# Audio tower on one core: the order of numerator, projection and maxima in the attention steps

## The chip, the cores and the metric

The kernel runs on one core of a Trainium2 chip. The metric is the device time in microseconds of one execution. The core has a tensor engine (TensorE, PE in the rows, its weight loads PEld), a vector engine (VectorE, DVE), a scalar engine (ScalarE, ACT), a general engine (GpSimd, POOL) and a queue engine (SyncE, SP). Each runs its own instructions in order and waits for the others by semaphores.

## What is computed

The input is 64 audio clips of 20,000 samples. Each becomes 125 frames, and from their power spectra, mel energies and logarithms a token of 13 coefficients and a projection to 192 columns. Behind it stand an attention block with random features (12 heads of 16, 64 features each) and a mixer block, both on the normalised tokens, with a residual sum. The attention is:

```python
def softmax_kernel(data, proj, is_query):
    ...
    data_dash = jnp.einsum('bhsd,md->bhsm', data_normalizer * data, proj)
    diag = 0.5 * data_normalizer ** 2 * jnp.sum(data * data, axis=-1, keepdims=True)
    if is_query:
        stab = jnp.max(data_dash, axis=-1, keepdims=True)
    else:
        stab = jnp.max(data_dash, axis=(-2, -1), keepdims=True)
    ...
    return ratio * (jnp.exp(data_dash - diag - stab) + EPS)
...
qp = softmax_kernel(q, proj, is_query=True)
kp = softmax_kernel(k, proj, is_query=False)
k_sum = jnp.sum(kp, axis=2)
d_inv = 1.0 / jnp.einsum('bhsm,bhm->bhs', qp, k_sum)
ctx = jnp.einsum('bhsm,bhsd->bhmd', kp, v)
out = jnp.einsum('bhsm,bhmd,bhs->bhsd', qp, ctx, d_inv)
return out.transpose(0, 2, 1, 3).reshape(B, S, DIM) @ Wo
```

## The kernel before

The kernel has three stages: the tokens, the attention over 64 samples, and the mixer over 64 samples. Attention and mixer are software pipelines written out by hand. A step `t` of the attention handles a different part of a different sample in each of its pieces, and a constant says how many steps a piece lags: Z = 6, KQ = 7, CT = 9, NU = 10, BK = 11, PJ = 13. Each engine has its own function `step(t, k, i)`, whose text order is the engine's instruction order; the loop is unrolled by eight (`j` is the step's number modulo four). `joined` runs steps 0 to 15 straight, steps 16 to 63 in a hardware loop, and then 16 steps in which a step of the attention's tail and one of the mixer's head alternate (`both`); these are called the ramp here. After them the mixer runs alone. Where an engine returns two functions, `step` and `step1`, `both` puts a piece of the mixer between them.

The pieces of a step, by the names that the text below uses:

- dash 0 to 3 (L873, TensorE): the features before the exponential, for queries (0, 1) and keys (2, 3). They alternate between banks 1 and 2. VectorE takes the maximum of each (L1062). A dash waits until the maximum of the dash two before it is out.
- raw (L944, TensorE): the plain queries and keys, into bank 0. ScalarE squares them (sq, L1046), VectorE sums them (dg_all, L1107).
- z (L903) and its copy zT (L1037): the tokens with the offsets, transposed, for the sample six steps back.
- key matmuls (L881), one per half, into banks 3 and 4; ScalarE takes the exponential (kf, L1005) and GpSimd splits it in two (kh L1181, kl L1187).
- query matmuls (L888), three per half, into the same two banks, each half behind the key's exponential of that half; ScalarE takes the exponential (qf, L1010). The key matmul of the next sample waits for the qf of that half.
- ctx (L933): the context of the sample nine steps back; VectorE adds its parts (csqz, L1093) and two DMAs per step move it into place (cbd, L863).
- num (L975): numerators and denominators of two samples, in every second step, into bank 7; ScalarE adds a column sum (csum L1024, nT L1028), back (L912) transposes, VectorE divides (rden L1072, rn L1084).
- rnT (L952): the normalised result of one sample, transposed; ScalarE copies it (L1050). The projection (L989) multiplies it into bank 0, and VectorE adds it to the residual (h, L1114).
- mxT (L918) and stab (L960): two small transposes for the keys' maximum over a group of four samples, in steps with j = 0, with stab and off on VectorE (L1078, L1100).

Before the change num runs in odd steps and back in the even step that follows. The projection and rnT of one sample stand in the same step.

## Time and profile before

| | us |
|---|---|
| median of 3 runs | 630.71 |
| lowest and highest | 629.67, 631.42 |
| the profiled execution | 627.44 |
| its span, first to last instruction | 625.6 |
| TensorE busy in the span | 582.9 (93%) |
| VectorE busy | 509.8 (81%) |
| ScalarE busy | 485.5 (78%) |
| GpSimd busy | 325.6 (52%) |

The profiled execution is 3.3 us below the median of the other runs. The attention's loop (steps 16 to 63) lies between 132.7 and 316.9 us, the ramp ends at about 380 us, and the mixer alone fills the rest. Busy time counts an engine's instructions only; the chain of work that ended last runs over TensorE for 69% of the span.

### The profile page before, as it was taken

The page shows a single profiled execution, that of the slowest core. Times are in us where ns is not written, and L with a number is a line of the kernel's source. Part 1 is how long each engine was busy: PE and PEld are TensorE (multiplying, and loading weights), DVE is VectorE, ACT ScalarE, POOL GpSimd, SP SyncE. Part 2 cuts the span into 40 slices and gives each one's busy share as a digit, 9 for nine tenths or more (in the row PEclk, how much of TensorE's full clock was granted, in tenths as well). Part 3 has the DMA queues.
Part 4 walks back from the last instruction along what each step waited for, and adds up shares of the span by engine and source line. Part 5 has one row for each costly group of instructions (what it writes and reads, how often), then busy time and mean ns, then how long its engine had stood idle before and what let it go on. Part 6 is the DMA issues. An engine that isn't in the chain of part 4 may idle for free.

```text
span 625.6 us, 18614 instructions
## 1 busy us (share of the span) xinstructions
PE 582.9 (93%) x5421; PEld 472.9 (76%) x5421; DVE 509.8 (81%) x1618; ACT 485.5 (78%) x1485; POOL 325.6 (52%) x561
## 2 busy tenths in 40 slices
PE   5898689999999999999999989999999999999986
PEld 2564335677777777777777779998899989999974
DVE  1689878899999999999977788888888888888663
ACT  3889735988888888888897677887777787778763
POOL 2336774987777777777778233333333333333220
PEclk9999855999999999999999999999999999999999
DMA  4430000111111111111111000000000000000011
GB/s 122 123 81 14 5 2 1 18 15 16 14 13 13 13 13 13 13 13 13 14 15 16 8 0 23 25 27 26 25 21 24 25 27 25 25 21 24 26 32 38
DMA packets 71229, 15.23 MB, mean 24 GB/s; under 512 B 61535, under 2 KB 70884, under 8 KB 71176
## 3 DMA queue, kind: packets, MB, share of 16 engines
q1 hardware_dynamic: 70618, 14.49, 11.2%
q8 instruction: 21, 0.34, 0.2%
q14 instruction: 32, 0.26, 0.1%
q10 hardware_dynamic: 558, 0.14, 0.1%
HBM read 5.21 MB, written 6.14 MB: 18 GB/s over the span
## 4 chain that ended last, share of the span: by engine, by line
PE 69%; DVE 7%; ACT 7%; issue 4%; DMA 0%; ACTq 0%; SPq 0%; DVEq 0%
PE bank L1382 8%; PE bank L989 8%; PE bank L873 6%; PE bank L1327 6%; PE bank L1355 6%; PE bank L975 4%; PE bank L1368 3%; PE bank L881 3%; PE bank L1398 3%; PE bank L1399 3%; PE bank L1342 3%; PE bank L888 3%; PE bank L933 3%; PE bank L1310 2%; PE bank L912 2%
## 5 line engine op out<-in xcount | busy, mean ns | idle before, releaser
L1187 POOL TENSOR_TENSOR kl<-kf,kh 125x768 f16<-125x768 f32 x64 | 105.2, 1643 | 9.4 <-POOL kh L1181 0.3
L1005 ACT ACTIVATE kf<-bank,ln 125x384 f32<-125x384 f32 x128 | 75.3, 590 | 22.6 <-PE bank L881 22.3
L1062 DVE TENSOR_REDUCE mxk<-bank 125x6 f32<-125x384 f32 x128 | 67.5, 550 | 20.0 <-PE bank L873 19.8
L1447 ACT ACTIVATE f_prob<-bank,f_nmax 125x125 f32<-125x125 f32 x192 | 67.5, 363 | 7.4 <-DVE f_nmax L1525 6.8
L1181 POOL CAST kh<-kf 125x768 f16<-125x768 f32 x64 | 52.7, 824 | 37.5 <-ACT kf L1005 23.3
L1653 POOL TENSOR_TENSOR f_rstd<-f_vare,neg_half 125x1 f32<-125x1 f32 x64 | 36.9, 577 | 64.5 <-DVE f_vare L1529 64.0
L1062 DVE TENSOR_REDUCE mx_all<-bank 125x384 f32 (+1 forms) x128 | 67.3, 547 | 0.8 <-issue 0.2
L989 PE MATMUL bank<-w_vo,rnT 84*125 84x192 f32 x256 | 55.3, 339 | 10.0 <-ACT rnT L1050 8.5
L989 PEld LDWEIGHTS bank<-w_vo,rnT 84*125 84x125 f32 x256 | 40.5, 187 | 17.8 <-ACT sq L1046 13.2
L873 PE MATMUL bank<-w_q,ysT_all 84*125 84x384 bf16 x128 | 45.8, 364 | 2.2 <-DVE mxk L1062 1.1
L1493 DVE TENSOR_TENSOR h_all<-bank,h_all 125x192 f32 (+1 forms) x64 | 22.7, 355 | 30.2 <-PE bank L1399 29.8
L873 PE MATMUL bank<-w_ke,ysT_all 84*125 84x384 bf16 x128 | 46.6, 374 | 0.0
L888 PE MATMUL bank<-zT,w_qe 120*128 120x125 bf16 x384 | 43.0, 221 | 0.6 <-ACT kf L1005 0.5
L881 PE MATMUL bank<-w_ke,zT 120*125 120x384 bf16 x128 | 42.7, 337 | 0.0
L1436 ACT ACTIVATE f_mixT<-bank 128x375 f32<-128x375 f32 x32 | 15.5, 485 | 32.6 <-PE bank L1345 32.6
L1010 ACT ACTIVATE qf_odd<-bank,ln 128x375 f32<-128x375 f32 x64 | 36.8, 574 | 5.0 <-PE bank L888 3.7
L1355 PE MATMUL bank<-f_wh,f_zTh 128*125 128x224 f32 x128 | 40.6, 317 | 0.0
L1382 PE MATMUL bank<-f_zTh,f_wh 128*128 128x504 f32 x96 | 40.2, 419 | 0.0
L1413 ACT ACTIVATE f_zTh<-bank 128x250 fp32r<-128x250 f32 x64 | 24.4, 381 | 19.2 <-PE bank L1310 18.4
L1046 ACT ACTIVATE sq<-bank 125x384 f32<-125x384 f32 x64 | 31.6, 494 | 9.8 <-PE bank L944 9.8
L1447 ACT ACTIVATION_READ_ACCUMULATOR f_prob<-bank,f_nmax 125x1 f32 x192 | 39.1, 203 | 0.0
L1382 PE MATMUL bank<-f_zTh,f_wl 128*128 128x504 f32 x96 | 38.8, 405 | 0.0
(243 smaller groups left out, 2127.0 us busy)
## 6 DMA issues: line engine op xcount, KB each, us to landing
out<-h_all SPq DMA_DIRECT2D x64, 93.8 KB
xg<-in_x SPq DMA_DIRECT2D x16, 195.3 KB
cbd<-csqz SPq DMA_DIRECT2D x128, 24.0 KB, 1.9
f_w<-in_f_w SPq DMA_DIRECT2D x1, 304.0 KB
f_w<-in_f_w SPq DMA_DIRECT2D x2, 152.0 KB
wqk_a<-in_wq SPq DMA_DIRECT2D x1, 144.0 KB
wqk_a<-in_wk SPq DMA_DIRECT2D x1, 144.0 KB
wv_a<-in_wv SPq DMA_DIRECT2D x1, 144.0 KB
```

The lines of the kernel that those rows point to most:

```text
L873: nc.tensor.matmul(dash_bank(t, c)[0:S, 0:HALF], ysT_all[:, t, :], w[0:KY, (c % 2) * HALF:(c % 2 + 1) * HALF], start=True, stop=True).then ...
L881: nc.tensor.matmul(B_X[half][0:S, 0:HALF], zT[u % 2][:, 1, :], w_ke[:, half * HALF:(half + 1) * HALF], start=True, stop=True).then_inc(p[" ...
L888: last = nc.tensor.matmul(B_X[half][:, n * S:(n + 1) * S], w_qe[:, f:f + 128], zT[u % 2][:, 0, :], start=True, stop=True)
L989: last = nc.tensor.matmul(B_RAW[0:S, 0:DIM], rnT[(j - PJ) % 2][:, n, :], w_vo[:, n, :], start=(n == 0), stop=(n == 1))
L1005: nc.scalar.activation(kf[u % 2][:, half * HALF:(half + 1) * HALF], B_X[half][0:S, 0:HALF], ACT.Exp, bias=ln4[0:S, :]).then_inc(a["ek"], 1)
L1062: nc.vector.reduce_max(mx_all[:, t, c * HH:(c + 1) * HH] if c < 2 else mxk[:, j, (c - 2) * HH:(c - 1) * HH], dash_bank(t, c)[0:S, 0:HALF]. ...
L1181: nc.gpsimd.tensor_copy(kh[(j - KQ) % 2][0:S, :], kf[(j - KQ) % 2][:, :]).then_inc(g["kh"], 1)
L1187: nc.gpsimd.tensor_tensor(kl[(j - KQ) % 2][0:S, :], kf[(j - KQ) % 2][:, :], kh[(j - KQ) % 2][0:S, :], ALU.subtract).then_inc(g["kl"], 1)
L1327: last = nc.tensor.matmul(B_S[0:S, e * S:(e + 1) * S], ql[:, s, :], kr[:, s, :], start=False, stop=(e == NE - 1), skip_group_check=True)
L1355: nc.tensor.matmul(B_V[0:S, 0:DIM + NH], zpart(x, u, s)[:, 0:S], w[:, r, 2 * DIM:FW], start=(k == 0), stop=(k == len(PASSES) - 1), skip_gr ...
L1382: last = nc.tensor.matmul(B_TILE[(n + u) % 2][:, 0:G * SP], w[:, r, n * 128:(n + 1) * 128], zpart(x, u).rearrange("p b s -> p (b s)"), sta ...
L1447: last = nc.scalar.activation(prob[u][:, e, 0:S], B_S[0:S, e * S:(e + 1) * S], ACT.Exp, bias=nmax[u][:, e:e + 1], accum_out=prob[u][:, e, ...
```

## The change

The change touches TensorE, ScalarE and VectorE in the attention; no instruction is added or taken away, and GpSimd's and SyncE's text stays.

- TensorE: num moves from near the end of an odd step (NU = 10) to the beginning of the next, even step (NU = 11), behind the first key matmul. The projection moves from the end of its step into the following one (ATT_SKEW and PJ 14), behind dash0; rnT keeps its lag under the new name RT = 13. z and the second key matmul move behind dash1, back behind ctx, and the first query matmuls, raw and rnT behind dash2. In the ramp the mixer's piece stands behind dash2.
- ScalarE: csum and nT move behind the first key exponential of the step, and the ramp loses its special order of ScalarE.
- VectorE: the sum of squares (dg_all) of a sample moves from the end of its step to the beginning of the next, h behind it; rden and rn move between the third and the fourth maximum.

```diff
-ATT_SKEW, FFN_SKEW = 13, 16
+ATT_SKEW, FFN_SKEW = 14, 16
...
-                def both(b, t):
-                    att1(b, b % 8, b // 8)
-                    att0(b + 1, (b + 1) % 8, (b + 1) // 8)
-                    mix0(t, t % 16, t // 16)
+                def both(b, t):
                     att0(b, b % 8, b // 8)
+                    mix0(t, t % 16, t // 16)
...
-    Z, KQ, CT, NU, BK, PJ = 6, 7, 9, 10, 11, ATT_SKEW
+    Z, KQ, CT, NU, BK, RT, PJ = 6, 7, 9, 11, 11, 13, ATT_SKEW
...
             if there(t - KQ, BATCH):
                 expand_k(t - KQ, j - KQ, 0)
+            b = t - NU
+            if (j - NU) % 2 and there(b, BATCH):
...
+                last.then_inc(p["num"], 1)
             if there(t, BATCH):
                 dash(t, 0)
+            b = t - PJ
+            if there(b, BATCH):
+                pe.wait_ge(a["rnT"], b + 1)
+                pe.wait_ge(a["sq"], t if there(t - 1, BATCH) else BATCH)
...
-                if due(t - PJ):
-                    pe.wait_ge(d["h"], t - PJ)
+                if due(t - PJ + 1):
+                    pe.wait_ge(d["h"], t - PJ + 1)
                 nc.tensor.matmul(B_RAW[0:S, 0:2 * DIM], ysT_all[:, t, :], w_raw[:, :], start=True, stop=True)\
                     .then_inc(p["raw"], 1)
```

TensorE, an even step of the loop without mxT and stab, before: from raw to the projection (the L-numbers are those of the pieces above; REGISTER_ALU and ISA set up counters and waits).

```order
L944 MATMUL bank0<-w_raw,ysT_all 125x384
L950 REGISTER_ALU
L952 MATMUL bank5<-ident,rn0 84x125 x2
L872 REGISTER_ALU
L873 MATMUL bank1<-w_ke,ysT_all 125x384
L885 REGISTER_ALU
L888 MATMUL bank4<-zT1,w_qe 128x125 x3
L872 REGISTER_ALU
L873 MATMUL bank2<-w_ke,ysT_all 125x384
L984 REGISTER_ALU
L985 REGISTER_ALU
L989 MATMUL bank0<-w_vo,rnT1 125x192 x2
```

TensorE, the same stretch after the change (L962 is raw, L970 rnT, L859 a dash, L867 a key matmul, L903 the projection, now of the next step).

```order
L962 MATMUL bank0<-w_raw,ysT_all 125x384
L970 MATMUL bank5<-ident,rn0 84x125 x2
L871 REGISTER_ALU
L874 MATMUL bank4<-zT1,w_qe 128x125 x3
L858 REGISTER_ALU
L859 MATMUL bank2<-w_ke,ysT_all 125x384
L866 ISA
L867 MATMUL bank3<-w_ke,zT0 125x384
L858 ISA
L859 ISA
L859 MATMUL bank1<-w_q0,ysT_all 125x384
L903 MATMUL bank0<-w_vo,rnT1 125x192 x2
```

The projection has moved behind the next step's key matmul and dash, and the dash into bank 1 (dash2) has left the place behind rnT for one ahead of the query matmuls.

TensorE, from an odd to an even step, after the change (L891 is num, L866 to L867 the key matmul into bank 3, L874 the query matmuls into bank 4); before it num stood between the query matmuls into bank 4 and the dash into bank 2.

```order
L874 MATMUL bank4<-zT0,w_qe 128x125 x3
L858 REGISTER_ALU
L859 MATMUL bank2<-w_ke,ysT_all 125x384
L866 ISA
L867 MATMUL bank3<-w_ke,zT1 125x384
L886 ISA
L891 MATMUL bank7<-qf_even1,cbd2 32x126 x6
L891 MATMUL bank7<-qf_odd1,cbd3 32x126 x6
L858 ISA
L859 ISA
L859 MATMUL bank1<-w_q0,ysT_all 125x384
L903 MATMUL bank0<-w_vo,rnT0 125x192 x2
```

num now stands directly behind the key matmul that opens the even step.

ScalarE, an even step: before, csum and nT stand ahead of the first key exponential (kf).

```order
L1023 REGISTER_ALU
L1024 ACTIVATE csum<-bank7 128x3
L1028 ACTIVATE nT<-bank7,csum 128x125 x3
L1004 ISA
L1005 ACTIVATE kf1<-bank3,ln4 125x384
L1036 REGISTER_ALU
L1037 ACTIVATE zT0<-bank5 120x250
```

ScalarE, the same place after (L991 is kf, L1012 csum, L1016 nT, L1021 zT).

```order
L990 ISA
L991 ACTIVATE kf1<-bank3,ln4 125x384
L1011 REGISTER_ALU
L1012 ACTIVATE csum<-bank7 128x3
L1016 ACTIVATE nT<-bank7,csum 128x125 x3
L1020 REGISTER_ALU
L1021 ACTIVATE zT0<-bank5 120x250
```

Only the key exponential and the two pieces of the pair have changed places; the order behind them is as it was.

## Rows read from the trace of the kernel before

**Rows 1.** Windows: stretch, length, busy PE PEld DVE ACT POOL, clock, DMA share, GB/s.
```profile
132.69:316.92 184.23, 176.72 (x2258) 146.41 (x2258) 166.25 (x408) 160.87 (x434) 136.31 (x156) 1.00 0.12 13
316.92:380.00 63.08, 58.20 (x591) 47.43 (x590) 48.15 (x174) 46.84 (x149) 35.58 (x65) 1.00 0.07 10
380.00:600.00 220.00, 218.99 (x1755) 198.12 (x1754) 184.10 (x710) 172.10 (x661) 73.21 (x206) 1.00 0.08 25
```

**Rows 2.** Timeline, ScalarE: start, us, instruction; steps 16 and 64.
```profile
132.69 0.40 ACT L1037 ACTIVATE zT<-bank 120x250 bf16<-120x250 f32 x1
...
316.92 0.37 ACT L1037 ACTIVATE zT<-bank 120x250 bf16<-120x250 f32 x1
```

**Rows 3.** Waits in the loop: total us, times, longest.
```profile
PEld bank L989 <- ACT sq L1046: 13.2, 24, 0.7
...
PE bank L989 <- ACT rnT L1050: 6.0, 12, 0.5
```

**Rows 4.** Timeline, an odd step of the loop and the copies behind num.
```profile
281.62 0.33 PE L881 MATMUL bank<-w_ke,zT 120*125 120x384 bf16 x1
...
282.39 0.18 PE L933 MATMUL bank<-yk_all,kh 126*128 x1
...
282.70 0.33 PE L888 MATMUL bank<-zT,w_qe 120*128 120x125 bf16 x3
...
283.24 0.33 PE L873 MATMUL bank<-w_ke,ysT_all 84*125 84x384 bf16 x1
...
283.41 0.33 PE L888 MATMUL bank<-zT,w_qe 120*128 120x125 bf16 x3
...
283.66 0.52 PE L975 MATMUL bank<-qf_even,cbd 128*32 128x126 f32 x10
...
284.66 0.81 PE L989 MATMUL bank<-w_vo,rnT 84*125 84x192 f32 x4
284.73 0.19 ACT L1024 ACTIVATE csum<-bank 128x3 f32<-128x3 f32 x1
...
284.95 0.88 ACT L1028 ACTIVATE nT<-bank,csum 128x125 f32<-128x125 f32 x3
...
285.31 0.33 PE L881 MATMUL bank<-w_ke,zT 120*125 120x384 bf16 x1
```

**Rows 5.** Timeline, the even step behind it, with mxT and stab.
```profile
285.93 0.55 PE L912 MATMUL bank<-ident,nT 128*125 128x128 f32 x3
...
286.31 0.27 PE L918 MATMUL bank<-ident,mxk 125*48 125x125 f32 x1
...
286.42 0.33 PE L873 MATMUL bank<-w_q,ysT_all 84*125 84x384 bf16 x1
...
286.89 0.33 PE L888 MATMUL bank<-zT,w_qe 120*128 120x125 bf16 x3
...
287.26 0.57 ACT L1010 ACTIVATE qf_odd<-bank,ln 128x375 f32<-128x375 f32 x1 [0.21 <-PE bank L888]
...
287.53 0.30 PE L960 MATMUL bank<-ident,stab 48*125 48x48 f32 x1
...
287.76 0.38 PE L873 MATMUL bank<-w_ke,ysT_all 84*125 84x384 bf16 x1
...
287.98 0.33 PE L888 MATMUL bank<-zT,w_qe 120*128 120x125 bf16 x3
...
288.10 0.37 ACT L1050 ACTIVATE rnT<-bank 84x250 f32<-84x250 f32 x1
...
288.59 0.62 PEld L989 LDWEIGHTS bank<-w_vo,rnT 84*125 84x125 f32 x4 [0.36 <-ACT sq L1046]
288.60 0.91 PE L989 MATMUL bank<-w_vo,rnT 84*125 84x192 f32 x4
...
289.35 0.33 PE L881 MATMUL bank<-w_ke,zT 120*125 120x384 bf16 x1
```

**Rows 6.** Waits in the ramp, 317 to 381 us.
```profile
PEld bank L989 <- ACT rnT L1050: 3.6, 7, 1.1
```

175 lines of the change are left out of this document (80 added, 95 removed).

## The prediction

> **What bounds the kernel now.** First the windows by stage [rows 1]. TensorE is busy for 177 of the 184 us of the attention loop, and the granted clock is 1.00 there and behind it, so the clock is not part of this argument. From 380 us on, in the mixer alone, it is busy 219 of 220 us. The change touches nothing in that stretch, so it can only shorten or lengthen what lies before it. The loop over steps 16 to 63 runs from the first to the last row of [rows 2], which are the zT copies of steps 16 and 64: 184.23 us for 24 pairs of steps, 7.68 us a pair.
>
> The waits of this stretch [rows 3] name one stall of TensorE that repeats: the load for the projection, for sq, in 24 of 24 pairs, and its matmul, for rnT, in 12. I therefore read one pair by start times, since starts are recorded and the ends of matmuls are modelled. An odd step [rows 4] runs without a stall: 281.62 to 285.31 is 3.69. It holds the two bursts that make it long, num with the dash behind it (283.66 to 284.66) and the projection (284.66 to 285.31, 0.65). An even step [rows 5], 285.31 to 289.35, is 4.04 and has less work, but stalls before its projection. What the projection waits for is a chain on ScalarE that starts with the first query matmuls: L888 at 286.89, qf at 287.26 (0.37 later), then sq, rnT at 288.10, ready after 0.37 at 288.47, projection at 288.60. From query matmuls to projection it is **1.71 us**, whatever TensorE does meanwhile. The projection that was waited for also takes 0.75 to the next start, not 0.65. Of these even steps those with j = 0 carry the two small transposes mxT (0.11) and stab (0.23). Since the average pair is 7.68 and this one 7.73, the other kind is near 7.62; stab is hidden in the stall today.
>
> **Costs by position.** From start to start [rows 4]: both key matmuls, two dashes and z 0.77 (281.62 to 282.39), ctx 0.31, query matmuls with raw and rnT 0.54, dash2 0.17, query matmuls 0.25 ahead of num, num with the dash behind it 1.00. A key matmul has the dash's 384 columns, so I count both at 0.17, which leaves 0.43 of the 0.77 for z, a key and a dash. A step's three query matmuls have 375 columns together, so 0.17 for them too; ahead of num they take 0.25, so num costs 0.08 ahead of itself. back costs 0.38 [rows 5]. I call the start of a step's first query matmuls E.
>
> **The odd step after the change.** num has left it. From E of the even step to this step's projection there stand: query matmuls, raw, rnT (0.54), query matmuls (0.17), dash3, first key matmul, dash0 (0.17 + 0.17 + 0.17), 1.22 in all. Today's even step has 0.54 + dash2 0.17 + 0.17 + dash3 0.17 = 1.05 there. So the move gives one matmul more of cover, 0.17, against a chain of 1.71, because the chain starts at the query matmuls, which moved behind dash2 too. ScalarE's order behind E (qf, sq, rnT) is the same, and it is free at E: in the odd step the other copies are done before it. So the projection starts at E + 1.71, takes 0.75, then dash1, z, key 0.43, ctx 0.31, dash2 0.17 bring the next E: **3.37 us**.
>
> **The even step after the change.** The first key matmul writes the bank that the first qf reads, so it waits for qf. Today the whole rest of the step lies between them, and no wait for it shows. Now there are 0.54 + 0.17 + 0.17 = 0.88 between E and it. It needs 0.37 to the start of qf, 0.57 for qf [rows 5], and 0.13 from the end of a copy to TensorE (288.47 to 288.60): 1.07. So it is late by 0.19. After a wait a 384-column matmul takes about 0.22 to the next start (dash2 at 287.76, which follows an idle sequencer, to 287.98), not 0.17. Then 0.08, num and dash0 1.00, projection 0.65 (rnT has been ready since E + 1.58), 0.43, ctx 0.31, back 0.38, dash2 0.17. Sum 1.07 + 0.22 + 0.08 + 1.00 + 0.65 + 0.43 + 0.31 + 0.38 + 0.17 = **4.31 us**. In each second pair mxT and stab now stand outside any stall of their own, 0.34, or 0.17 a pair.
>
> New pair: 3.37 + 4.31 + 0.17 = 7.85, against 7.68. The pure TensorE work is the same as before; the wait ahead of the projection shrinks in the odd step, a new one stands ahead of the key matmul in the even, and stab lost its cover. 24 times 0.17 is **+4.1 us**.
>
> **What is hidden.** back needs nT in the step in which num runs. On ScalarE qf, sq, rnT, qf and the key copy run from E + 0.37 to about E + 2.4, and num is out by then; csum (284.73 to nT at 284.95: 0.22) and nT (0.88) [rows 4] follow and are out at about E + 3.5, and TensorE comes to back at E + 3.76. Cover 0.2 to 0.3. Without it, each tenth costs 24 x 0.1 = 2.4 us. The DMAs of csqz into cbd are issued in the same place, and num reads them a step later than before; no new wait there, nor behind them on SP's queue. GpSimd's order is untouched, and ctx, which frees its tiles, stays inside its slack. VectorE: 166 of 184 us busy [rows 1]. Laid out against the times above, its last maximum of an even step ends at E + 2.1, its h of the odd step at E + 3.3, raw needs it at E + 3.5, and dash3 of the odd step needs the second maximum with 0.1 to spare. If that is gone, up to 0.19 is still covered by the key matmul's wait. rden and rn now follow each other without a maximum between, some 0.1 more on VectorE, covered by its idle 0.7 a pair.
>
> **The first steps and the ramp.** Steps 12 to 15 are like the loop with less in them; I put them at zero, bounded by the loop's own price, 2 pairs x 0.17. In the 16 ramp steps, attention's tail shares the step with the mixer. There the projection waits for rnT in 7 steps, 3.6 us of load wait [rows 6], since transposing and projecting stand in one step. That goes. In return back, two steps with little beside it, waits for nT: the end of num to back takes about 0.3 for the drain of the last matmul, 0.22, 0.88 and 0.13, 1.5, the projection and ctx cover 0.96 and, in the last pair, 0.65: 0.5 + 0.85 lost. One more step (ATT_SKEW 14) still fits the 16, with its work moved and not added. Net of 3.6 and 1.4, and less what other waits of the stretch take back: I take **-1.5 us**, between -4.9 (all of TensorE's idle time in the ramp window, 63.1 - 58.2 [rows 1]) and +3.
>
> Sum: +4.1 - 1.5 = +2.6. On the profiled execution's 627.44 that is 630.0; the median of the runs, 630.71, lies 3.3 above that execution, so the predicted time is 630.71 + 2.6 = **633.3 us**. A measurement of this kernel can tell about 0.3% from no change, that is 1.9 us.
>
> **A rule to weigh.** In [rows 5] the load and the first matmul of the waiting projection start together, 288.59 and 288.60: nothing was loaded ahead. The Trainium skill, "TensorE: Matmul & The Clock Gate", in its section on the array's architecture, says that TensorE's queue is a partial reorder window which pulls weight loads ahead of matmuls in flight. By that rule the waited-for projection would cost 0.65 in its new place, 0.10 x 24 = 2.4 us less, and the sum would be 630.9. The trace disagrees at today's wait, in which the load itself carries the semaphore, so I keep 0.75.
>
> **Rivals.** (1) The key matmul's wait isn't last, or its restart and the 0.08 ahead of num vanish in it. The first alone makes the even step 4.31 - 0.24, the pair 7.61, the loop -1.7, and with the ramp -3.2: 627.5. For it speaks that 0.19 rests on three readings of 0.01 to 0.05 each; against it that no edit brings qf earlier. Chance 0.2. (2) The cover is enough after all and the loop runs at TensorE's pure work: 3.69 + 3.93 less today's stall of 0.66 + 0.10 is 6.86 a pair, with mxT and stab 7.03: 24 x 0.65 = -15.6, with the ramp -17: 613.6. Against it stands the chain of 1.71, whose order isn't edited. 0.05. (3) The ramp gives most of its idle time, -4.9 in place of -1.5: 629.9, within 0.3%. 0.13. (4) Slower still: back waits for nT, or dash3 for the maximum. The place is the even step, where csum can only start behind the key copy; it decides from 0.3 us of lateness on, and 0.2 beyond that costs 24 x 0.2 = 4.8: 638.1. 0.12. The forecast keeps 0.50, with 630.5 to 636.5 as its own range.
>
> The range over the cases is 627.0 to 639.0, which leaves out (2) and the outer parts of (1) and (4). Slower by over 0.3%, above 632.6: (4) and most of the forecast, 0.55. Within 0.3%: (3), the low end of the forecast and the near side of (1), 0.27. Faster: the rest of (1), and (2), 0.18.
>
> **What would show it.** In the new profile's loop the projection should still wait for rnT or sq once a pair, by about 0.5 in odd steps, and start 1.7 behind the query matmuls; a new wait should stand ahead of the key matmul, named qf, about 0.2; the gap between zT copies two steps apart should average 7.85. No wait of back for nT, of dash3 for VectorE or of raw for h over 0.1. The ramp should lose its waits for rnT and gain two for nT. The prediction is wrong if the pair is under 7.7, which would mean that the key matmul's wait or the 1.71 doesn't hold.

## The result: 1.6% slower

| | median us | lowest to highest | runs |
|---|---|---|---|
| before | 630.19 | 628.12 to 631.42 | 4 |
| changed | 639.96 | 639.47 to 640.48 | 4 |

The ratio is 1.0159, with an interval of 1.0129 to 1.0188. The forecast was 633.3 us, the range ended at 639.0. In the later runs the kernel before stood at 627.3 to 628.4 us as the median of 7 to 20 runs, and the changed one at 640.47 beside 627.6, a ratio of 1.0195. So the change costs 9.8 us by the first measurement and 12.9 by the second; what differs is the kernel before.

### The profile page after: what moved, and what is told of

It is laid out like the page before. It is cut to its first block, busy times and chain, and to the rows that moved or that the text cites. A ratio compares the mean times of both kernels' runs of the same rounds, so it can differ in the third digit from the quotient of the medians.

```text
span 638.4 us, 18566 instructions
## 1 busy us (share of the span) xinstructions
PE 598.5 (94%) x5421; PEld 477.2 (75%) x5421; DVE 507.5 (79%) x1618; ACT 488.7 (77%) x1485; POOL 325.6 (51%) x561
## 4 chain that ended last, share of the span: by engine, by line
PE 72%; ACT 6%; DVE 5%; issue 3%; ACTq 0%; DVEq 0%
PE bank L1369 8%; PE bank L903 7%; PE bank L859 7%; PE bank L1314 6%; PE bank L1342 6%; PE bank L891 4%; PE bank L867 4%; PE bank L1355 3%; PE bank L1385 3%; PE bank L1386 3%; PE bank L1329 3%; PE bank L935 3%; PE bank L874 3%; PE bank L1297 2%; PE bank L943 2%
## 5 line engine op out<-in xcount | busy, mean ns | idle before, releaser
L1046 DVE TENSOR_REDUCE mx_all<-bank 125x384 f32 (+1 forms) x128 | 70.1, 548 | 23.1 <-PE bank L859 22.6
L991 ACT ACTIVATE kf<-bank,ln 125x384 f32<-125x384 f32 x128 | 74.2, 580 | 0.5 <-PE bank L867 0.5
L1640 POOL TENSOR_TENSOR f_rstd<-f_vare,neg_half 125x1 f32<-125x1 f32 x64 | 37.1, 579 | 63.3 <-DVE f_vare L1516 62.9
L903 PE MATMUL bank<-w_vo,rnT 84*125 84x192 f32 x256 | 56.2, 343 | 1.4
L996 ACT ACTIVATE qf_odd<-bank,ln 128x375 f32<-128x375 f32 x64 | 36.7, 573 | 17.2 <-PE bank L874 17.2
L859 PE MATMUL bank<-w_q,ysT_all 84*125 84x384 bf16 x128 | 47.6, 376 | 1.8 <-DVE mxk L1046 0.7
L903 PEld LDWEIGHTS bank<-w_vo,rnT 84*125 84x125 f32 x256 | 41.9, 189 | 9.5 <-ACT rnT L1034 7.6
L867 PE MATMUL bank<-w_ke,zT 120*125 120x384 bf16 x128 | 46.1, 360 | 3.0 <-ACT qf_odd L996 1.4
L859 PE MATMUL bank<-w_ke,ysT_all 84*125 84x384 bf16 x128 | 47.2, 369 | 0.2
L874 PE MATMUL bank<-zT,w_qe 120*128 120x125 bf16 x384 | 43.4, 222 | 0.0
L1369 PE MATMUL bank<-f_zTh,f_wh 128*128 128x504 f32 x96 | 40.4, 421 | 2.4 <-ACT f_q L1410 2.0
L1369 PE MATMUL bank<-f_zTh,f_wl 128*128 128x504 f32 x96 | 38.9, 405 | 0.0
L996 ACT ACTIVATE qf_even<-bank,ln 128x375 f32<-128x375 f32 x64 | 36.7, 573 | 2.8 <-PE bank L874 2.8
```

What stands on the lines that cost most here:

```text
L859: nc.tensor.matmul(dash_bank(t, c)[0:S, 0:HALF], ysT_all[:, t, :], w[0:KY, (c % 2) * HALF:(c % 2 + 1) * HALF], start=True, stop=True).then ...
L867: nc.tensor.matmul(B_X[half][0:S, 0:HALF], zT[u % 2][:, 1, :], w_ke[:, half * HALF:(half + 1) * HALF], start=True, stop=True).then_inc(p[" ...
L874: last = nc.tensor.matmul(B_X[half][:, n * S:(n + 1) * S], w_qe[:, f:f + 128], zT[u % 2][:, 0, :], start=True, stop=True)
L903: last = nc.tensor.matmul(B_RAW[0:S, 0:DIM], rnT[(j - PJ) % 2][:, n, :], w_vo[:, n, :], start=(n == 0), stop=(n == 1))
L991: nc.scalar.activation(kf[u % 2][:, half * HALF:(half + 1) * HALF], B_X[half][0:S, 0:HALF], ACT.Exp, bias=ln4[0:S, :]).then_inc(a["ek"], 1)
L996: nc.scalar.activation(qf(u)[:, 3 * half:3 * half + 3, 0:S], B_X[half][:, 0:3 * S].rearrange("p (n s) -> p n s", n=3), ACT.Exp, bias=ln4[: ...
```

## The profile after, stage by stage

I cut every profile at four marks: the start of the zT copies of steps 6, 16 and 64, and the start of the statistics (BATCH_NORM_STATS2 of f_stats) for the mixer's seventeenth sample. All stage times below come from these. The first three columns of numbers are differences in us, the pair is the loop divided by 24.

| profile | before step 6 | steps 6 to 16 | loop (pair) | ramp | the rest |
|---|---|---|---|---|---|
| before | 98.5 | 34.2 | 184.2 (7.676) | 61.1 | 247.6 |
| before, second profile | 98.5 | 34.2 | 184.2 (7.676) | 61.0 | 247.2 |
| changed | 102.2 | 35.8 | 188.5 (7.854) | 65.2 | 246.7 |
| changed, second profile | 99.2 | 38.7 | 188.5 (7.855) | 66.4 | 247.0 |

The time before step 6 lies in work that isn't edited and varies between executions (98.0 to 102.2 over all kernels here; 101.8 once, in proj_mid, with the old attention). The mixer alone has not moved. What the change costs stands in three places: first steps +1.6 to +4.4, loop +4.3, ramp +4.0 to +5.3.

The windows of the changed kernel, which answer to [rows 1] (same columns; loop, ramp):

```profile
138.00:326.50 188.50, 186.90 (x2258) 147.67 (x2257) 164.50 (x409) 164.72 (x432) 136.10 (x156) 1.00 0.11 13
326.50:391.66 65.16, 56.99 (x576) 47.66 (x575) 45.93 (x168) 44.74 (x143) 35.28 (x64) 0.97 0.07 8
```

In the loop the clock is full, and TensorE's busy time went up by 10.2 us, from 176.72 to 186.90, for the same 2258 matmuls. The ends of matmuls are modelled, so busy time is not work done: the loop got 4.3 us longer while it looks busier. In the ramp TensorE is idle for 8.2 us (4.9 in [rows 1]), and the mean clock is under 1.

The waits of the loop's weight loads, where [rows 3] stood before (total, times, longest):

```profile
PEld bank L903 <- ACT rnT L1034: 7.2, 24, 0.3
PEld bank L867 <- ACT qf_even L996: 4.8, 23, 0.4
PEld bank L867 <- ACT qf_odd L996: 4.7, 24, 0.2
```

The projection (L903) still waits once a pair, now by 0.3 us, and the key matmul (L867) waits for qf in both steps, 0.20 each. The starts of one pair (L874 query matmuls, L891 num, L859 dashes, L943 back), which answer to [rows 4, 5]:

```profile
280.82 0.33 PE L874 MATMUL bank<-zT,w_qe 120*128 120x125 bf16 x3
...
281.81 0.13 PEld L867 LDWEIGHTS bank<-w_ke,zT 120*125 120x125 bf16 x1 [0.20 <-ACT qf_odd L996]
...
282.45 0.62 PEld L903 LDWEIGHTS bank<-w_vo,rnT 84*125 84x125 f32 x4 [0.31 <-ACT rnT L1034]
...
283.20 0.33 PE L859 MATMUL bank<-w_q,ysT_all 84*125 84x384 bf16 x1
...
284.14 0.33 PE L874 MATMUL bank<-zT,w_qe 120*128 120x125 bf16 x3
...
285.13 0.13 PEld L867 LDWEIGHTS bank<-w_ke,zT 120*125 120x125 bf16 x1 [0.19 <-ACT qf_even L996]
...
285.44 0.25 PEld L891 LDWEIGHTS bank<-qf_even,cbd 128*32 128x32 f32 x10 [0.17 <-issue]
...
286.22 0.38 PE L859 MATMUL bank<-w_q,ysT_all 84*125 84x384 bf16 x1
...
286.44 0.81 PE L903 MATMUL bank<-w_vo,rnT 84*125 84x192 f32 x4
287.09 0.33 PE L859 MATMUL bank<-w_q,ysT_all 84*125 84x384 bf16 x1
...
287.83 0.57 PE L943 MATMUL bank<-ident,nT 128*125 128x128 f32 x3
288.24 0.33 PE L859 MATMUL bank<-w_ke,ysT_all 84*125 84x384 bf16 x1
288.41 0.33 PE L874 MATMUL bank<-zT,w_qe 120*128 120x125 bf16 x3
```

From query matmuls to the projection of the odd step it is 1.63 us. The odd step takes 3.32 (280.82 to 284.14), the even one, to the query matmuls at 288.41, 4.27. The projection that waited takes 0.75 to the next start (282.45 to 283.20), the other one 0.65 (286.44 to 287.09).

This pair takes 7.59 and not the average 7.85, for it has neither mxT nor stab. The next one has both, and its even step ends so (L949 is stab):

```profile
291.73 0.33 PE L874 MATMUL bank<-zT,w_qe 120*128 120x125 bf16 x3
...
295.61 0.57 PE L943 MATMUL bank<-ident,nT 128*125 128x128 f32 x3
296.11 0.30 PE L949 MATMUL bank<-ident,stab 48*125 48x48 f32 x1
296.34 0.38 PE L859 MATMUL bank<-w_ke,ysT_all 84*125 84x384 bf16 x1
296.56 0.33 PE L874 MATMUL bank<-zT,w_qe 120*128 120x125 bf16 x3
```

The even step takes 4.83 (291.73 to 296.56), and the pair, from 288.41, takes 8.15. From back to dash2 it is 0.73 instead of 0.41 (287.83 to 288.24), and dash2 takes 0.22 instead of 0.17, so stab costs 0.37 there. All 12 pairs without the two transposes take 7.59, so the 12 with them take 8.12 on average, which is (188.5 - 12 x 7.59) / 12. In the kernel before the two kinds took 7.62 and 7.73. The pairs without transposes have thus not become slower; the loop's +4.3 us stands in the other twelve, 0.39 each.

In the ramp two waits stand out, f_q, which is new, and f_z, 1.8 in the kernel before (both come from the mixer, f_q on ScalarE and f_z on VectorE; L1369 is the mixer's tile matmul, L1297 its z transpose):

```profile
PEld bank L1297 <- DVE f_z L1528: 3.0, 4, 1.7
...
PEld bank L1369 <- ACT f_q L1410: 2.9, 2, 1.4
```

The longest wait for f_z, and what ran beside it:

```profile
335.35 0.56 POOL L1640 TENSOR_TENSOR f_rstd<-f_vare,neg_half 125x1 f32<-125x1 f32 x1
...
336.75 1.83 DVE L1528 TENSOR_SCALAR f_z<-h_all,f_mv,f_rstd 125x192 f32<-125x192 f32 x1
336.83 1.64 POOL L1174 TENSOR_TENSOR kl<-kf,kh 125x768 f16<-125x768 f32 x1
...
338.42 0.56 POOL L1640 TENSOR_TENSOR f_rstd<-f_vare,neg_half 125x1 f32<-125x1 f32 x1
...
338.63 0.43 PE L1297 MATMUL bank<-ident,f_z 125*128 125x125 f32 x2 [1.61 <-DVE f_z L1528]
```

f_z takes 1.83 instead of 0.37. It didn't wait for its f_rstd, which is the one of 335.35, out at 335.91; the one of 338.42 belongs to the next sample. It ends at 338.58, 0.11 behind the end of GpSimd's kl. In the twenty profiles of this case every f_z of over 0.45 us, 67 of them, ends 0.11 to 0.12 us behind the end of a GpSimd instruction (kh, kl or f_k) that ran beside it, so f_z is held by that work and not by a semaphore. Not each overlap holds it: in query_ahead_stab an f_z that started 0.14 ahead of kl took 0.37. TensorE is idle for 1.61, and in the two windows from there the granted clock is 0.91 and 0.75 (its lower level is 1.2 GHz of 2.4), which makes 3.4 us at half clock; in the second profile it is 6.8:

```profile
336.50:341.50 5.00, 3.02 (x51) 2.12 (x48) 3.79 (x11) 2.97 (x8) 4.71 (x5) 0.91 0.09 12
341.50:346.50 5.00, 4.62 (x41) 4.13 (x38) 2.34 (x8) 3.51 (x11) 2.62 (x4) 0.75 0.11 13
```

## The experiments

All are edits of the changed kernel, but for before_again, before_fill, before_fill_wide, proj_mid and proj_last, which are the kernel before or edits of it. Each stands against the kernel before on the same chip.

| kernel | median us | ratio, interval | steps 6-16 | pair | ramp |
|---|---|---|---|---|---|
| query_ahead | 647.65 | 1.0320 (1.0287 to 1.0352) | 35.7 | 8.289 | 64.6 |
| query_ahead_stab | 646.24 | 1.0284 (1.0259 to 1.0310) | 38.4 | 8.307 | 62.5 |
| key_behind_dash | 648.77 | 1.0326 (1.0285 to 1.0367) | 37.6 | 8.250 | 66.4 |
| pool_ramp | 639.75 | 1.0183 (1.0146 to 1.0221) | 36.1 | 7.856 | 66.3 |
| qa_rn_last | 647.46 | 1.0304 (1.0265 to 1.0343) | 36.7 | 8.285 | 65.2 |
| rn_last | 639.22 | 1.0189 (1.0154 to 1.0224) | 36.7 | 7.920 | 64.6 |
| mixer_last | 634.47 | 1.0103 (1.0070 to 1.0137) | 38.8 | 7.854 | 59.5 |
| after_again | 640.47 | 1.0195 (1.0161 to 1.0229) | 38.7 | 7.855 | 66.4 |
| num_ahead_key | 637.68 | 1.0152 (1.0109 to 1.0194) | 36.7 | 7.949 | 61.0 |
| qa_dg_last | 644.11 | 1.0246 (1.0198 to 1.0294) | 38.3 | 8.288 | 59.5 |
| head_fill | 631.99 | 1.0071 (1.0044 to 1.0099) | 35.3 | 7.853 | 59.5 |
| head_order | 632.80 | 1.0091 (1.0071 to 1.0112) | 37.0 | 7.857 | 59.6 |
| sq_half | 630.74 | 1.0048 (1.0033 to 1.0064) | 35.9 | 7.765 | 59.5 |
| before_again | 628.12 | 1.0001 (0.9982 to 1.0020) | 34.2 | 7.676 | 61.0 |
| before_fill | 628.63 | 1.0023 (1.0004 to 1.0041) | 36.5 | 7.681 | 60.8 |
| before_fill_wide | 632.23 | 1.0082 (1.0055 to 1.0109) | 36.0 | 7.716 | 60.9 |
| proj_mid | 629.08 | 1.0009 (0.9984 to 1.0034) | 35.0 | 7.682 | 62.9 |
| proj_last | 633.86 | 1.0076 (1.0047 to 1.0105) | 34.2 | 7.676 | 67.0 |

Those from num_ahead_key to sq_half start from mixer_last.

### The loop: more cover for ScalarE's chain

query_ahead moves dash2 from ahead of the query matmuls to behind rnT, so that it covers both waits:

```diff
             if there(t, BATCH):
-                dash(t, 2)
         def step1(t, k, i):
...
                 last.then_inc(p["rnT"], 1)
+            if there(t, BATCH):
+                dash(t, 2)
```

> The changed kernel with one piece moved back: dash2 stands behind rnT again, so the first query matmuls, raw and rnT start 0.17 us earlier against everything that waits for their copies. Theory (two ScalarE chains behind the query matmuls set the pace: 1.63 us to the projection in odd steps, 1.0 to the key matmul in all): in an odd step TensorE now has 1.39 of its own to cover the 1.63, and 1.05 to cover the 1.0. Both stalls shrink, a pair of steps goes from 7.85 to about 7.36 us, the loop is 12 us shorter, and the time is about 628 us, slightly under the kernel before. Rival (the changed order costs by something that doesn't hang on the query matmuls, such as numerator and transposes in one step): the pair stays within 0.1 of 7.85, 638 to 640 us.

key_behind_dash exchanges the first key matmul with dash0:

```diff
+            if there(t, BATCH):
+                dash(t, 0)
             if there(t - KQ, BATCH):
                 expand_k(t - KQ, j - KQ, 0)
```

> The changed kernel with one exchange: dash0 ahead of the first key matmul (the numerators stay behind the key matmul). Theory: the key matmul's wait for qf, 0.2 in every step, gets another dash as cover and vanishes; in odd steps the projection's chain of 1.63 takes up what is gained, in even steps it is a gain of 0.19 plus 0.05 for the restart: pair 7.61 instead of 7.85, 5.8 us less, about 634 us. Rival (the wait only shows what another wait would take anyway, in even steps as well): no change, 640.

In both the key matmul's wait is gone, and both are slower than the changed kernel's 639.96, by 7.7 and 8.8 us. The waits of query_ahead's loop:

```profile
PEld bank L859 <- issue: 18.8, 47, 0.7
PEld bank L859 <- DVE mxk L1046: 8.7, 24, 0.4
```

"issue" is time for which the profile shows no releaser. Both waits for ScalarE (7.2, and 4.8 and 4.7) are gone and the dashes (L859) wait for VectorE's maxima of the keys instead. Its timeline shows how:

```profile
303.19 0.33 PE L859 MATMUL bank<-w_ke,ysT_all 84*125 84x384 bf16 x1
...
303.52 0.33 PE L859 MATMUL bank<-w_ke,ysT_all 84*125 84x384 bf16 x1
...
303.82 0.55 DVE L1046 TENSOR_REDUCE mxk<-bank 125x6 f32<-125x384 f32 x1
304.28 0.30 DVE L1093 RECIPROCAL rden<-bank 125x24 f32<-125x24 f32 x1
304.51 0.37 PE L859 MATMUL bank<-w_q,ysT_all 84*125 84x384 bf16 x1 [0.49 <-DVE mxk L1046]
304.62 0.51 DVE L1097 TENSOR_TENSOR rn<-bank,rden 125x336 f32<-125x336 f32 x1
...
305.04 0.55 DVE L1046 TENSOR_REDUCE mxk<-bank 125x6 f32<-125x384 f32 x1
...
305.64 0.38 PE L859 MATMUL bank<-w_q,ysT_all 84*125 84x384 bf16 x1
```

There are two banks for four dashes. dash2 starts at 303.19, its maximum is through at about 304.4, and only then can dash0 start (304.51). The fourth maximum waits behind rden and rn until 305.04, and dash1 behind it until 305.64. In key_behind_dash dash2 stands where it was, and dash0 comes nearer to it: it waits for the same maximum, 0.44 at 307.06, and the pair is 8.250. A dash that comes later leaves VectorE idle where it has nothing else in its order: it is busy for 164.5 of 188.5 us, 6.85 us a pair, and was idle for 1.0 a pair in the changed kernel.

query_ahead_stab moves the transpose of stab to the same place, ahead of dash2.

> As query_ahead, and the small stab transpose of each fourth step stands behind rnT, ahead of dash2. Theory: it lies in the stall ahead of the projection again (0.24 left there, stab takes 0.23), so 12 times 0.23 us, 2.8 us less than query_ahead. Rival (the stall isn't there any more, or stab is awaited by VectorE's off with the third maximum behind it): no difference to query_ahead, or up to 2 us more.

The pair stayed at 8.3: what stab costs TensorE is hidden once VectorE comes last. qa_rn_last puts rden and rn behind the fourth maximum in query_ahead, rn_last does so in the changed kernel:

```diff
+            if there(t, BATCH):
+                maxima(t, j, i, 3)
             b = t - BK
             if (j - BK) % 2 and there(b, BATCH):
...
-            if there(t, BATCH):
-                maxima(t, j, i, 3)
```

> The order of the changed kernel, with the third scores behind the transposes of rn (as in query_ahead), and with the reciprocal and the product rn of VectorE behind the fourth maximum instead of between the third and the fourth. Theory: what took query_ahead from the forecast 7.36 us per pair of steps to 8.29 is VectorE's chain third scores, third maximum, rden (0.30), rn (0.51), fourth maximum, second scores of the next step, so moving rden and rn out of it takes 0.8 to 0.9 us out of each pair: a pair at 7.4 to 7.5, loop 24 x 0.8 = 19 to 21 us shorter than query_ahead's 198.9, total 627 to 629 us, and the wait of TensorE for VectorE's third and fourth maxima (L859, 16 us in query_ahead) falls to under 5 us. Rival: the waits for maxima come from the late third scores themselves, in both steps of the pair, and rden and rn lie in slack: 645 to 648 us as query_ahead.

> The changed kernel with only VectorE's reciprocal and product rn moved behind the fourth maximum. Theory: in the changed kernel VectorE's chain is just hidden behind the chain of ScalarE that ends in the projection (fourth maximum at about 2.1 us from the first query matmuls, where the second scores begin at about 2.1), so this alone changes the pair by no more than 0.1 us: 638 to 640 us. Rival: the fourth maximum is what ends last in the steps with a numerator behind them, and the pair falls by 0.2 to 0.4 us: 630 to 635 us.

The theory of qa_rn_last fell: 8.285. Behind the fourth maximum rden and rn stand ahead of the first maximum, dg and h of the next step, and raw waits for h (12.5 us over 24 waits, 5.8 in query_ahead). rn_last, 7.920, came as its theory said, within 0.1. Next I took dg out of that ring, on top of mixer_last:

```diff
-            b = t - 1
-            if there(b, BATCH) and not opening(t):
-                dve.wait_ge(a["sq"], t)
...
                 maxima(t, j, i, 3)
+                dve.wait_ge(a["sq"], t + 1)
+                nc.vector.reduce_sum(dg_all[:, t, :], sq[j % 2][:, :].rearrange("p (h d) -> p h d", d=DH), AX)\
+                    .then_inc(d["dg"], 1)
```

> mixer_last with the third scores behind the transposes of rn (as in query_ahead), and with VectorE's sum dg back behind the fourth maximum of its own step, where the kernel before had it. Theory: what holds query_ahead and qa_rn_last at 8.29 us per pair is the ring raw scores, third scores, third maximum, first scores, first maximum, dg, h, raw scores (TensorE waits 0.57 us for h in front of the raw scores, and h stands behind dg on VectorE); with dg (0.45 to 0.54 us) out of the ring a step loses about 0.45, a pair 0.8 to 0.9: pair 7.4 to 7.5, total 621 to 625 us. Rival: h waits for the projection and not for dg, and the ring is another: pair over 7.9, total 634 us or more.

The wait for h is back at 5.6, and the pair is still 8.288, with the dashes waiting for mxk as in query_ahead. So neither of the two moves on VectorE is enough alone; both together weren't run. What these four and key_behind_dash share is that dash0 comes sooner behind dash2 than VectorE's maximum of dash2 allows. Which order of VectorE would carry it I have not found, and it may be that none does. Nor did a run move stab alone back behind rnT, with dash2 left in its place: whether the 0.37 us that it costs in each fourth step can be had back that way stays untested.

### The loop: what the two waits for ScalarE cost

num_ahead_key exchanges num, which runs in even steps, with the first key matmul:

```diff
-            if there(t - KQ, BATCH):
-                expand_k(t - KQ, j - KQ, 0)
             b = t - NU
...
                 last.then_inc(p["num"], 1)
+            if there(t - KQ, BATCH):
+                expand_k(t - KQ, j - KQ, 0)
```

> mixer_last (the changed kernel with the mixer's piece behind the rn transposes in the joined steps) with the numerator ahead of the first key matmul in the even steps, instead of behind it. It covers that matmul's wait for ScalarE's qf copy in the even steps; VectorE is idle for 0.80 us there and isn't late. Theory (each wait of TensorE in an even step costs its full length): pair 7.854 - 0.19 = 7.66 us, loop 4 to 5 us shorter, 629 to 631 us. Rival: something else is last in the even step (the scores' maxima, or ScalarE, whose key copy comes later), and the time stays at 633 to 635 us or rises.

It was the rival's side: 7.949. Its even step without mxT and stab, from the query matmuls at 283.55 to the next at 287.92:

```profile
284.52 0.52 PE L889 MATMUL bank<-qf_even,cbd 128*32 128x126 f32 x10
...
285.68 0.81 PE L903 MATMUL bank<-w_vo,rnT 84*125 84x192 f32 x4
...
287.32 0.40 PEld L943 LDWEIGHTS bank<-ident,nT 128*125 128x125 f32 x3 [0.20 <-ACT nT L1016]
```

num starts 0.97 us behind the query matmuls and the projection 2.13; in the changed kernel, with the wait for qf ahead of them, these are 1.30 and 2.30 (284.14 to 285.44 and 286.44). So the wait was a loss of 0.17 up to the projection. But the key matmul now stands behind num, ScalarE's next kf starts at 2.17 and not 1.92, nT behind it at 2.84 and not 2.60, and back waits for nT: it starts at 3.77 and not 3.69, and the step takes 4.37 and not 4.27. These waits of back for nT are 12 in the loop, 2.4 us. In the steps with transposes that stand at the turn of the hardware loop num gains less, and they take 5.02 to 5.06, mostly 4.83 in the changed kernel.

sq_half shortens ScalarE's chain by leaving out half of the squares (and clears both sq buffers once at the start, not shown):

```diff
-                nc.scalar.activation(sq[j % 2][:, :], B_RAW[0:S, 0:2 * DIM], ACT.Square, scale=0.125 ** 0.5).then_inc(a["sq"], 1)
+                nc.scalar.activation(sq[j % 2][:, 0:DIM], B_RAW[0:S, 0:DIM], ACT.Square, scale=0.125 ** 0.5).then_inc(a["sq"], 1)
```

> mixer_last with ScalarE's square of the raw scores over 192 of its 384 columns (the other half is left out, so the output isn't the reference's), which shortens ScalarE's chain from the first query matmuls to the projection by an estimated 0.2 us and nothing else. Theory: in the odd steps the projection waits for that chain and the wait is paid in full, in the even ones the numerator covers it: pair 7.854 - 0.2 = 7.65 us, total 629 to 631 us. Rival A: VectorE's maxima end just behind it (second scores need the fourth maximum, about 2.1 us from the first query matmuls), and the pair falls by under 0.1: 633 to 635 us. Rival B: both steps gain, pair 7.45, 624 to 626 us.

```profile
PEld bank L859 <- DVE mxk L1048: 2.2, 12, 0.2
...
PEld bank L903 <- ACT rnT L1034: 1.0, 6, 0.2
```

The projection's wait fell from 7.2 to 1.0 us and the loop by 2.1 (0.09 a pair). That is rival A: the maxima are next, and they show up as a new wait of 2.2 us. The total is below rival A's since the first steps took 35.9 and not 38.8, which is another matter (below). It is the odd step that gains, 3.24 instead of 3.32; the even ones stay at 4.27 and 4.78. ScalarE's chain is thus what is last in the odd step, but only by 0.1 us.

### The ramp

pool_ramp puts GpSimd's mixer piece ahead of kh and kl, since I took f_z to wait for an f_rstd that was late behind them:

```diff
                 def both(b, t):
-                    att0(b, b % 8, b // 8)
                     mix0(t, t % 16, t // 16)
+                    att0(b, b % 8, b // 8)
```

> The changed kernel, with GpSimd's two pieces exchanged in the 16 ramp steps: the mixer's reciprocal root (f_rstd) ahead of the attention's kh and kl. Theory on the ramp: f_z on VectorE waits up to 1.6 us for an f_rstd that is queued behind kl, TensorE stands still for it and its clock falls for some us behind. Exchanged, the ramp is 2 to 4 us shorter, 636 to 638 us. Rival (kh and kl then wait for VectorE's f_vare, which moves the wait to ctx, or the ramp's loss is that of the back transposes waiting for nT): within 1 us of 640, or slower.

66.3 us, no gain. f_rstd is early now, at 329.82 for the second f_z, and that f_z still takes 1.45:

```profile
337.15 1.64 POOL L1174 TENSOR_TENSOR kl<-kf,kh 125x768 f16<-125x768 f32 x1
...
337.46 1.45 DVE L1528 TENSOR_SCALAR f_z<-h_all,f_mv,f_rstd 125x192 f32<-125x192 f32 x1
```

It ends 0.12 behind kl, so f_rstd wasn't the cause. And zt_all came late (1.6 us, once), with 3.4 us at half clock behind it. mixer_last changes TensorE's order of pieces:

```diff
                 def both(b, t):
                     att0(b, b % 8, b // 8)
-                    mix0(t, t % 16, t // 16)
                     att1(b, b % 8, b // 8)
+                    mix0(t, t % 16, t // 16)
                     mix1(t, t % 16, t // 16)
```

> The changed kernel with TensorE's order in the sixteen joined steps changed back in one thing: the mixer's first piece stands behind all of the attention step, its rn transposes among it, and not between the two halves. Theory: the ramp's loss of about 4 us comes from that piece standing ahead of work on which ScalarE waits (2 waits for f_q of 1.4 and 1.0 us each, which ScalarE gives late since it sits at the rnT copy, and z transposes that wait up to 1.7 us for f_z and are followed by 5 to 7 us at half clock). With it last, the ramp takes 61 to 62 us instead of 65.2, total 636 to 637 us, and no stretch at half clock. Rival: the loss is that of attention's drain, now one step longer, and stays: 639 to 640 us.

> The changed kernel as it is. Theory: the marks of its first profile hold: first steps (zT copy of step 6 to that of step 16) 35.8 us, pair 7.85, ramp 65 us with a stretch at half clock, mixer 163.1; what varies is the time before step 6 (98 to 102 us). Total 639 to 641 us. Rival: the half clock in the ramp or the longer first steps are chance of that one execution: ramp 62 or first steps 34.3 us.

In the same job mixer_last is 6.0 us faster than the changed kernel, more than its theory said, and after_again confirms the pair and the half clock in the ramp, but not the first steps: 38.7 and not 35.8. The ramp's window:

```profile
326.30:385.80 59.50, 55.27 (x576) 45.84 (x575) 47.05 (x167) 44.57 (x143) 34.88 (x64) 1.00 0.08 9
```

The clock is full throughout, the waits of the loads for f_q are 1.5 us (2.9 in the changed kernel) and those for f_z 1.8 (3.0), and the ramp is even 1.5 us shorter than in the kernel before. The difference to the changed kernel is 5.7 and 6.9. Of it the half clock, 3.4 and 6.8 us long, costs at most half its length, an estimated 1.7 and 3.4 us; the rest is the waits. query_ahead_stab, whose ramp had no stretch at half clock but the same waits for f_q, took 62.5.

Is the 1.5 us the projection's cover, as I had forecast? proj_mid and proj_last give that to the kernel before alone (in proj_last `att1` stands behind `mix2`):

```diff
                     mix0(t, t % 16, t // 16)
-                    att1(b, b % 8, b // 8)
                     mix1(t, t % 16, t // 16)
+                    att1(b, b % 8, b // 8)
                     mix2(t, t % 16, t // 16)
```

> The kernel before, in the sixteen joined steps alone with the projection on TensorE behind the mixer's second piece (value pass) instead of ahead of it; its loop, first steps and mixer are untouched. Theory: the ramp of mixer_last (59.5 us, against 61.0 to 61.1 in the kernel before) is shorter because the projection no longer waits for the rnT copy (3.6 us over 7 waits in the kernel before, [rows 6]), and that can be had without the rest of the change: ramp 58.5 to 60 us, total 625.5 to 627 us against 627.4. Rival: h, and with it VectorE's part of the mixer, comes later by the value pass (about 0.9 us), and the ramp stays at 61 or grows, 627.5 to 629 us.

> The same with the projection behind the mixer's third piece too, which is the place that mixer_last gives it (ahead of the next joined step). Theory: as proj_mid or up to 1 us better where the third piece covers more of the waits; 625 to 627 us. Rival: VectorE waits for the projection with its sum h, and the normalisation of the mixer behind that in its order comes too late for the z transposes of the next step: ramp 62 us or more, 628.5 us or more.

No: ramps of 62.9 and 67.0 instead of 61.0. The rival had it. In proj_last the waits of TensorE's loads for rnT go down from 3.6, but those for f_z go up from 1.8 us to

```profile
PEld bank L1310 <- DVE f_z L1541: 8.7, 8, 2.2
```

because VectorE's h waits for the projection (16.7 us, 9.9 in the kernel before), with the mixer's normalisation behind it. One of them, a gap of 1.9 us, is followed by 3.4 us at half clock, at most 1.7 of the 6.0. Why mixer_last's ramp is the shorter one stays open.

### The first steps

From about 72 us on, the granted clock is at half (in the changed kernel's first profile with 3.4 us at full in between), and the moment it rises differs: 109.6 and 109.2 us in the two profiles of the kernel before, 115.3 and 121.4 in those of the changed one. Windows of the kernel before, then of the changed kernel's second profile (clock third from the end):

```profile
108.00:110.00 2.00, 2.00 (x24) 1.58 (x22) 1.67 (x5) 1.49 (x5) 1.36 (x6) 0.61 0.00 0
110.00:112.00 2.00, 2.00 (x26) 1.35 (x23) 2.00 (x5) 2.00 (x6) 1.85 (x3) 1.00 0.17 20
```

```profile
104.00:106.00 2.00, 1.84 (x7) 1.03 (x6) 1.89 (x5) 1.28 (x4) 1.41 (x1) 0.50 0.00 0
...
120.00:122.00 2.00, 2.00 (x30) 1.47 (x25) 0.43 (x2) 1.16 (x5) 1.22 (x2) 0.66 0.11 12
```

Between 99 and 120 us the only place with TensorE's array idle is step 8 (1.84 of 2.00 in the window from 104), at mxT and stab. The change put mxT behind dash0, where at step 8 neither num nor a projection runs yet. In mixer_last (L910 is mxT, L949 stab):

```profile
104.26 0.11 PEld L910 LDWEIGHTS bank<-ident,mxk 125*48 125x48 f32 x1 [0.66 <-DVE mxk L1046]
...
105.58 0.28 PEld L949 LDWEIGHTS bank<-ident,stab 48*125 48x125 f32 x1 [0.46 <-DVE stab L1068]
```

head_fill fills both waits with matmuls that nobody reads:

```diff
+            if isinstance(t, int) and t == 8:
+                for n in range(2):
+                    nc.tensor.matmul(B_C[0:S, 0:HALF], ysT_all[:, t, :], w_q0[0:KY, 0:HALF], start=True, stop=True)
             if j == 0 and there(t - 4, BATCH):
```

> mixer_last with two extra matmuls of 384 columns, whose result nobody reads, ahead of each of the two waits for VectorE in step 8 (transpose of the maxima, transpose of stab), the only places between 99 and 122 us where the trace shows TensorE without a matmul in flight. Theory: these two short gaps (0.07 and 0.09 us, behind waits of 0.66 and 0.46) are what makes the clock rise at 115 to 122 us instead of 109; filled, it rises by 112 us and steps 6 to 16 take 34 to 36 us instead of 38.8: 630 to 632 us. Rival: the gaps don't matter, rise and total as in mixer_last, 633 to 635 us.

head_order instead moves mxT and dash1 in step 8 to where the kernel before had them:

```diff
+            early = isinstance(t, int) and t == 8
+            if not early:
...
             if there(t - KQ, BATCH):
                 expand_k(t - KQ, j - KQ, 1)
+            if early:
```

> mixer_last with one step changed, step 8: the transpose of the maxima (mxT) and the second scores stand behind the z transposes and the second key matmul there, as in the kernel before, and not ahead of them. Theory: the change put mxT where at step 8 nothing covers its wait for the fourth maximum (0.66 us), since projection and numerator don't run yet; that idle time is what puts off the rise of the clock. So with this alone the clock rises at 105 to 112 us and steps 6 to 16 take 34.5 to 36 us, 630.5 to 632.5 us. Rival: what helped in head_fill were the extra matmuls as such and not the order, and rise and time stay as in mixer_last (117 us or later, 634 to 635).

head_fill came as its theory said: the clock is up at 105.6 us, in the window from 104 already, and steps 6 to 16 take 35.3 instead of 38.8. Its median is 2.5 us under mixer_last's, and seven of its ten runs lie below all four of that.

```profile
104.00:106.00 2.00, 2.00 (x10) 1.32 (x8) 1.64 (x4) 0.88 (x3) 0.93 (x1) 0.60 0.00 0
106.00:108.00 2.00, 1.74 (x13) 1.11 (x14) 1.25 (x4) 1.45 (x4) 1.57 (x2) 1.00 0.00 0
```

head_order came in between (37.0 us, rise at 115.6): mxT has no wait now, but stab waits 0.94 and leaves a gap of 0.47 us at 105. The gap had moved.

This supports the gaps as a cause and doesn't settle their price. The intervals of mixer_last, head_fill and head_order overlap, the rise at 105.6 stands in one profile, and the profile of mixer_last also has 3.4 us at half clock from 124.4 on, which the gaps don't explain. With the same two gaps the rise came at 114.1 (pool_ramp), 114.9 (sq_half), 115.3, 117.5 (mixer_last) and 121.4, 7 to 16 us behind them, and the steps took 35.8 to 38.8. Nor is the clock all: in head_fill it rises 4 us sooner than in the kernel before, and the steps still take 1.1 us more than its 34.2. That part has no cause here.

The Trainium skill, "TensorE: Matmul & The Clock Gate", in its part on the clock gate, says that the clock follows how busy the array has been recently. By and large these profiles agree: nine of them have a gap of 1.4 to 1.9 us in TensorE's work with 3.4 or 6.8 us at half clock at or behind it. But one such gap, 1.58 us in proj_mid, had none, and mixer_last's clock fell at 124.4 without one. Would the kernel before gain from the same?

> The kernel before, as it is, for a second profile. Theory: TensorE's clock rises to full at 109 to 111 us from the span's start again and steps 6 to 16 take 34 to 35 us, so that the later rise in the changed kernel (115 to 122 us, steps 6 to 16 in 35.8 to 38.8) belongs to the change; ramp 61 to 62 us, all at full clock. Rival: the time of the rise is chance, here too at 115 us or later, steps 6 to 16 at 36 us or more, and then the first steps say nothing of the change.

> The kernel before, with the same extra matmuls of head_fill in step 8. Theory: here mxT is covered already and only the wait for stab (0.33 us) is open, so the clock's rise moves from 109.5 to no earlier than 105 us and steps 6 to 16 gain 0 to 1.5 us: 626 to 628 us. Rival: the extra matmuls, two of which stand where TensorE does not wait, cost 0.6 us and bring nothing: 628 to 629 us.

```diff
         def dash(t, c):
...
+            if isinstance(t, int) and 5 <= t < 8:
+                pe.wait_ge(d["max"], 19)
+                nc.tensor.matmul(B_C[0:S, 0:HALF], ysT_all[:, t, :], w_q0[0:KY, 0:HALF], start=True, stop=True)
```

> before_fill with one more extra matmul ahead of each of the four scores of steps 5, 6 and 7, where TensorE waits for VectorE's maxima (0.28 to 0.64 us at a time, 93 to 101 us). Theory: a TensorE that is kept busy from 93 us on gets the full clock earlier, before 103 us, and the first steps gain 1.5 to 4 us: 624 to 626.5 us, faster than both kernels. Rival: VectorE and not TensorE sets these steps, so that an earlier rise brings them nothing, or the extra matmuls come late for VectorE and cost up to 12 x 0.2 us: 627 to 631 us.

It doesn't. before_again repeats the first profile to 0.1 us, and proj_last has 34.2 too; proj_mid, whose first steps are also the old ones, has 35.0. All lie below the changed kernel's 35.8 to 38.8, so the difference is the change's. In before_fill the clock does rise earlier, at 106.6, but TensorE then runs into the first transfer of cbd:

```profile
117.22 0.84 PE L981 MATMUL bank<-qf_even,cbd 128*32 128x126 f32 x10 [1.68 <-DMA cbd<-csqz]
```

It waits 1.68 us (0.30 and 0.48 in the two profiles of the kernel before), and the clock is back at half from 117 to 120 us; steps 6 to 16 take 36.5. proj_mid had the same wait, 1.58, with an early rise too, 6.5 us behind the zT copy of step 6 where the kernel before has 11. before_fill_wide is slower still. No kernel here beat the one before.

## The prediction against the runs, step by step

- **The loop, +4.1: right in the sum, by two errors that cancel.** Measured +4.3, a pair of 7.854 against 7.85. But the forecast was 7.68 for a pair without mxT and stab and 8.02 with them, and they took 7.59 and 8.12. The odd step was forecast at 3.37 and took 3.32, the even one 4.31 and 4.27. The 0.34 for the two transposes was taken from their places in the kernel before and was 0.53: stab, forecast at 0.23, costs 0.37. So the sum's +0.06 for pairs without transposes was -0.03, and its +0.29 for the others was +0.39.
- The chain from query matmuls to projection was 1.71, and is 1.63; **the wait of the key matmul** was forecast at 0.19 and is 0.20. It is a loss up to the projection, as num_ahead_key shows, but back's cover for nT is small behind it: nT is out at 287.61 and back starts at 287.83. The prediction had put this cover at 0.2 to 0.3.
- **The rule weighed** went the way of the row: the waited-for projection costs 0.75 and the other 0.65. By the reorder window of the Trainium skill, "TensorE: Matmul & The Clock Gate", in the section on the array's architecture, it would be 0.65 both times, and the measurement decides; at a wait on the load itself this trace shows no load pulled ahead.
- **VectorE's slack** was rightly put at about 0.1 us, but I gave it 0.12 of chance as a rival and did not see that it stands in the way of every cure tried here. sq_half got 2.1 us for 6.2 us of wait.
- **The rivals.** The key matmul's wait did show (1), the loop didn't run at TensorE's pure work (2), the ramp didn't give its idle time (3), and back has no wait for nT in the loop (4). None of them was what happened.
- **The first steps, "I put them at zero": wrong**, by +1.6 and +4.4 in the two profiles. I looked at steps 12 to 15 alone and took the clock out of the argument since it is 1.00 in the loop. But at step 8 the move of mxT opens a gap while the clock is still at half, and the rise comes 6 to 12 us later; how much of the loss that is stays open, as head_fill is 1.1 us above the kernel before with an early rise. The zero was read off the windows of the loop and not of what lies before it.
- **The ramp, "I take -1.5", wrong in size and sign**: +4.0 and +5.3. The projection's wait for rnT did go from the list, and the two waits for nT came, 0.8 us and not 1.35. But the 3.6 us were taken as a gain of the ramp; proj_mid and proj_last show in the kernel before that a later projection delays h and with it f_z. And I had read "in the ramp the mixer's piece stands behind dash2" without its price: it stands there ahead of the query matmuls and rnT, while ScalarE's order has the mixer behind rnT. ScalarE waits for rnT 8.8 us (4.8 before), TensorE's loads wait for f_q 2.9 us, and behind a stall for f_z stands the half clock. mixer_last takes the half clock away with one line, and part of these waits. Its ramp is the forecast's -1.5, which is luck, since the reason given for it fell. The bound of +3 was too low, as it held nothing for a stall's effect on the clock.
- Together: the medians differ by 9.8, 7.2 more than forecast. In the first pair of profiles the first steps add 1.6, the ramp 5.5 (4.0 + 1.5) and the loop 0.2 to the forecast, 7.3. That this meets the 7.2 is in part luck: the two profiled executions differ by 12.8, of which 3.7 lie before step 6, in work that isn't edited, and the mixer gives 0.9 back. In the second pair the edited stretches add 11.5.

## What to carry to other kernels

When a change reorders a pipeline, read its first and last steps as closely as its loop: pieces that cover a wait in the steady state aren't there yet, or are gone. Where two pipelines are merged, the order of the pieces has to be the same on each engine; one engine ahead of the other costs a wait on both. Where a loop has two kinds of steps, forecast and measure each kind: here the average hid one that gained and one that lost. And when one stall is cured, look first at who stands 0.1 us behind it: here three engines have 6.85 to 7.8 us of work in a pair of 7.85, and a wait taken from TensorE came back from VectorE, or from ScalarE by nT.
